# Two weight units used unsplit in fp32, two-group K and V units, 512-column V fills, and a new order of the early DMAs and fills

**Trace summary.** One profiled execution on the slowest core, in us unless ns is written; L12 is line 12 of the kernel. 1 busy time (PEld: TensorE's weight loads), 2 busy tenths in 40 slices (PEclk: granted clock), 3 DMA queues, 4 the chain that ended last, 5 costly groups with the idle time before them and its releaser, 6 DMA issues.

```text
span 222.7 us, 4383 instructions; the slowest of 8 cores (219.0 to 222.7 us)
## 1 busy us (share of the span) xinstructions
PE 201.2 (90%) x1709; PEld 189.2 (85%) x1709; DVE 142.3 (64%) x331; ACT 136.7 (61%) x274; POOL 105.6 (47%) x62
## 2 busy tenths in 40 slices
PE   1786986998998998999999999999999999988994
PEld 1674975997987997998898999997999999887993
DVE  3182976458889677899465565618577656547681
ACT  2338239735476836975669867788536988751830
POOL 4355745951404183499504456438950268126400
PEclk9966799699999999999999999999999999999999
DMA  5993899400493235386810623225371232000001
GB/s 114 182 305 131 149 349 274 176 3 0 88 377 103 80 109 191 118 227 195 271 43 1 191 96 113 78 97 188 116 245 38 79 113 79 0 3 0 1 3 47
DMA packets 8437, 27.70 MB, mean 124 GB/s; under 512 B 928, under 2 KB 2144, under 8 KB 8416
## 3 DMA queue, kind: packets, MB, share of 16 engines
q1 hardware_dynamic: 8368, 27.39, 40.8%
q10 hardware_dynamic: 48, 0.02, 0.0%
HBM read 27.13 MB, written 0.28 MB: 123 GB/s over the span
## 4 chain that ended last, share of the span: by engine, by line
PE 61%; DMA 12%; ACT 9%; DVE 7%; POOL 5%; issue 2%; SPq 2%; DVEq 0%; ACTq 0%
PE fill L254 28%; PE acc L254 14%; PE C L993 7%; DMA heads<-in_cT 5%; DMA stage<-in_w_units 5%; POOL ring_lo L471 4%; PE S L972 4%; ACT ring_hi L516 3%; PE C L922 2%; PE fill L930 2%; ACT scores L557 2%; PE PT L982 1%; PE PT L910 1%; DVE z L661 1%; DMA bv_scratch<-bv_raw 1%
## 5 line engine op out<-in xcount | busy, mean ns | idle before, releaser
L471 POOL TENSOR_TENSOR ring_lo<-stage,ring_hi 128x1024 fp32r<-128x1024 f32 x39 | 94.4, 2435 | 91.4 <-ACT ring_hi L516 91.3
L516 ACT ACTIVATE ring_hi<-stage 128x1024 fp32r<-128x1024 f32 x44 | 45.8, 1062 | 11.2 <-DMA stage<-in_w_units 11.1
L254 PE MATMUL fill<-hT_hi,ring_hi 128*128 128x256 f32 x108 | 32.6, 306 | 3.2 <-POOL ring_lo L471 2.5
L254 PE MATMUL fill<-hT_hi,ring_lo 128*128 128x256 f32 x108 | 30.5, 287 | 0.0
L254 PE MATMUL fill<-hT_lo,ring_hi 128*128 128x256 f32 x108 | 29.1, 292 | 0.0
L777 DVE SCALAR_TENSOR_TENSOR ctxT_lo<-C,small_sb,ctxT_hi 128x256 fp32r<-128x256 f32 x32 | 14.0, 479 | 18.9 <-ACT ctxT_hi L595 18.9
L254 PEld LDWEIGHTS fill<-hT_hi,ring_hi 128*128 128x128 f32 x108 | 21.1, 196 | 5.0 <-POOL ring_lo L471 2.7
L574 ACT ACTIVATE kT_early<-fill,bk_rel 128x256 f32<-128x256 f32 x28 | 11.7, 471 | 18.2 <-PE fill L254 18.2
L254 PEld LDWEIGHTS fill<-hT_hi,ring_lo 128*128 128x128 f32 x108 | 21.2, 196 | 0.0
L254 PE MATMUL fill<-ring_hi,c_hi 128*128 128x256 f32 x68 | 20.8, 306 | 0.0
L254 PEld LDWEIGHTS fill<-hT_lo,ring_hi 128*128 128x128 f32 x108 | 20.2, 195 | 0.3
(11 more groups left out here) (109 smaller groups left out, 493.4 us busy)
## 6 DMA issues: line engine op xcount, KB each, us to landing
stage<-in_w_units SPq DMA_DIRECT2D x44, 512.0 KB, 4.3
bv_rel<-bv_scratch SPq DMA_DIRECT2D x4, 512.0 KB, 6.1
rows_sb<-in_rows SPq DMA_DIRECT2D x1, 896.0 KB, 12.8
x_sb<-in_x SPq DMA_DIRECT2D x1, 256.0 KB, 2.7
heads<-in_cT SPq DMA_DIRECT2D x1, 256.0 KB, 11.9
out<-x_sb SPq DMA_DIRECT2D x2, 128.0 KB, 1.8
small_sb<-in_small SPq DMA_DIRECT2D x1, 188.0 KB, 3.7
masks<-in_masks SPq DMA_DIRECT2D x1, 160.0 KB, 10.7
```

Of the source, the lines that this page charges most:

```text
L254: done = pe.matmul(out, weights(a, part), moving(b, part), start=(first and n == 0), stop=(last and n == len(products) - 1))
L471: pool.tensor_tensor(lo[:, :], raw(key[0])[:, :], hi[:, :].bitcast(F32), ALU.subtract).then_inc(unit_lo[False].sem, 1)
L516: act.activation(unit(u)[0][:, :], raw(u)[:, :], ACT.Copy).then_inc(unit_hi.sem, 1)
```

**Starting point.**

| what | before |
|---|---|
| median of 3 runs | 226.01 us (224.54 to 226.05) |
| the profiled execution's own time / its span | 224.49 us / 222.7 us |
| PE, PEld busy | 201.2 us (90%), 189.2 us (85%) |
| DVE, ACT, POOL busy | 142.3 us (64%), 136.7 us (61%), 105.6 us (47%) |
| chain that ended last, by engine | PE 61%, DMA 12%, ACT 9%, DVE 7%, POOL 5%, issue 2%, SPq 2% |
| longest waits of PE | for the load of small_sb 5.0 us, for ring_lo 2.5 us, for q 2.2 us |
| mean granted clock of the eight cores | 0.969 to 0.992 |

**Task.**

```python
# layer 0: H = 256, 16 heads of 16; self attention with a mask, cross attention on the context, MLP
ln_out = layernorm(x, ln1_s, ln1_b); q, k, v = split(ln_out @ w_qkv + b_qkv, 3)
x = x + attention(q, k, v, ltor_mask) @ w_ao + b_ao
q = layernorm(x, ln2_s, ln2_b) @ w_q + b_q; k, v = split(ctx @ w_kv + b_kv, 2)
x = x + attention(q, k, v, cross_mask) @ w_co + b_co
x = x + gelu(layernorm(x, ln3_s, ln3_b) @ w1 + b1) @ w2 + b2
# layer 1: 16 heads of 128; twice a wide cross attention on the same context, then an MLP
for i in (1, 2):
    h = layernorm(x)
    qh, kh, vh = h @ wq[i] + bq[i], ctx @ wk[i] + bk[i], ctx @ wv[i] + bv[i]   # 256 -> 16 heads x 128
    kh, vh = concat(kh, bias_k[i]), concat(vh, bias_v[i])                      # one more key
    x = x + softmax(qh @ kh.T / sqrt(128)) @ vh @ wo[i] + bo[i]
x = x + gelu(layernorm(x) @ w_fc1 + b_fc1) @ w_fc2 + b_fc2
```

**Modification.** The units ("self", "qk") and ("k", 0), the first two that are used, are not split: TensorE reads them from their stage buffers in plain fp32, against the normalised x (kept in z) and the raw context. 42 units are split instead of 44. K units and V units replace the mixed ones, each with two groups; a V fill is one block of 128 tokens against 512 columns. The warm matmuls read a zeroed tile, so that they don't wait for a load, and there are 24 in place of 21 ahead of K0. The subtraction and the store of the V bias rows come before the first normalisation; their reloads are 8 of 256 KB in three buffers in place of 4 of 512 KB in two. The context is loaded ahead of the second unit, the bias rows of all layers behind the sixth. The split of the context moves from ahead of K0 to behind Q0. The fills are placed anew: 11 in place of 7 up to the second normalisation, 28 in place of 26 before the second wide layer, 32 in all as before. K and V slots hold 14 groups instead of 12.

```diff
 CTX_SLOTS = 2
-KV_SLOTS = 12
+KV_SLOTS = 14
...
-BV_CHUNK = 4
+BV_SLOTS = 3
+GROUPS = LAYERS * PAIRS // 2
...
-    s = norm_steps(0) + [("set_up",), ("K0", SELF), ("Q0", SELF), ("mask",), ("bias_rows",)]
+    s = [("stats", 0), ("bias_rows",), ("z", 0), ("turn", 0), ("set_up",), ("K0", SELF), ("Q0", SELF), ("mask",)]
...
 FILLS_BEFORE = {
-    ("T0", SELF, 0): 1, ("O0", SELF, 0): 1, ("E0", SELF, 2): 1, ("O0", SELF, 3): 1, ("out0", SELF): 1, ("z", 1): 2,
-    ("Q0", CROSS): 1, ("E0", CROSS, 0): 1, ("T0", CROSS, 0): 2, ("O0", CROSS, 2): 1, ("O0", CROSS, 3): 1,
-    ("ctx0", CROSS, 1): 1, ("out0", CROSS): 1, ("stats", 2): 1, ("turn", 2): 1, ("up", 0, 0): 1, ("z", 3): 2,
-    ("turn", 3): 1, ("Q", 0): 1, ("T", 0): 2, ("N", 7): 1, ("out", 7): 1, ("turn", 4): 2, ("Q", 8): 1, ("T", 8): 2,
+    ("S0", SELF, 0): 2, ("T0", SELF, 0): 1, ("O0", SELF, 0): 1, ("T0", SELF, 1): 1, ("E0", SELF, 2): 1, ("T0", SELF, 2): 1,
+    ("O0", SELF, 3): 1, ("out0", SELF): 1, ("z", 1): 2,
+    ("Q0", CROSS): 1, ("E0", CROSS, 0): 1, ("T0", CROSS, 0): 2, ("O0", CROSS, 3): 1,
+    ("ctx0", CROSS, 1): 1, ("out0", CROSS): 1, ("stats", 2): 2, ("turn", 2): 1, ("z", 3): 2,
+    ("turn", 3): 1, ("T", 0): 2, ("N", 7): 1, ("out", 7): 1, ("turn", 4): 1, ("Q", 8): 1, ("T", 8): 1,
     ("PV", 9): 1,
 }
-V_FIRST = {2, 7, 10, 15}
 
 SPLITS_BEFORE = {
-    ("z", 0): 2, ("E0", SELF, 0): 2, ("E0", SELF, 1): 1, ("T0", SELF, 1): 1, ("O0", SELF, 1): 1, ("T0", SELF, 3): 1,
+    ("mask",): 1, ("E0", SELF, 0): 2, ("E0", SELF, 1): 1, ("T0", SELF, 1): 1, ("O0", SELF, 1): 1, ("T0", SELF, 3): 1,
     ("O0", SELF, 3): 2, ("S0", CROSS, 0): 1, ("E0", CROSS, 1): 1, ("T0", CROSS, 3): 1, ("O0", CROSS, 3): 1,
     ("ctx0", CROSS, 1): 2, ("up", 0, 0): 1, ("up", 0, 2): 1, ("down", 0, 0): 1, ("up", 0, 3): 1, ("down", 0, 1): 1,
     ("down", 0, 2): 1, ("turn", 3): 2, ("T", 1): 1, ("out", 0): 1, ("T", 3): 1, ("out", 2): 1, ("N", 5): 1, ("T", 6): 1,
     ("out", 6): 1, ("PV", 7): 1, ("z", 4): 3, ("turn", 4): 1, ("T", 9): 1, ("S", 11): 1, ("T", 11): 1, ("T", 12): 1,
-    ("S", 13): 1, ("T", 14): 1, ("stats", 5): 1, ("up", 1, 0): 1,
+    ("S", 13): 1, ("T", 14): 1, ("stats", 5): 1,
 }
-LO_BY_DVE = {("kv", 8), ("w2", 0, 0), ("kv", 9), ("kv", 11), ("qo", 12)}
+LO_BY_DVE = {("k", 4), ("w2", 0, 0), ("v", 4), ("k", 5), ("qo", 12)}
+
+RAW = (("self", "qk"), ("k", 0))
 
 SINGLES_BEFORE = {
-    ("split_c",): ("K0", SELF), ("K0", CROSS): ("ctx0", SELF, 1), ("V0", SELF): ("T0", SELF, 0),
+    ("split_c",): ("mask",), ("K0", CROSS): ("ctx0", SELF, 1), ("V0", SELF): ("T0", SELF, 0),
     ("V0", CROSS): ("S0", CROSS, 0),
 }
 
 WARM_BEFORE = {
-    ("turn", 0): 13, ("K0", SELF): 8, ("turn", 5): 23, ("up", 1, 0): 9,
+    ("turn", 0): 21, ("K0", SELF): 3, ("turn", 5): 23, ("up", 1, 0): 9,
 }
 
...
-USES.update({("kv", g): (("V", g), ("K", g)) if g in V_FIRST else (("K", g), ("V", g)) for g in range(LAYERS * PAIRS)})
+USES.update({("k", i): (("K", 2 * i), ("K", 2 * i + 1)) for i in range(GROUPS)})
+USES.update({("v", i): (("V", i, 0), ("V", i, 1)) for i in range(GROUPS)})
...
-    fills = [st for g in range(LAYERS * PAIRS) for st in USES["kv", g]]
+    fills = list(USES["k", 0])
+    for i in range(GROUPS):
...
     units = sorted(USES, key=lambda u: whole.index(USES[u][0]))
-    s = placed(whole, [("split", u) for u in units], SPLITS_BEFORE)
...
-        bv_rel = [sb(f"bv_rel_{n}", [P, BV_CHUNK * 2 * HD1]) for n in range(2)]
+        bv_rel = [sb(f"bv_rel_{n}", [P, 4 * HD1]) for n in range(BV_SLOTS)]
...
         @block.sync
         def _(sp):
             def load_unit(n):
-                if n >= STAGES:
+                if n >= STAGES and UNITS[n - STAGES] in RAW:
...
             sp.dma_start(x[:, :, :], dram["x"].rearrange("(t p) d -> p t d", p=P)).then_inc(x_loaded, DMA)
+            sp.dma_start(bv_raw[:, :, :], dram["bv_xv"]).then_inc(bv_loaded, DMA)
             sp.dma_start(small[:, :], dram["small"]).then_inc(small_loaded, DMA)
             load_unit(0)
+            sp.dma_start(c_raw[:, :, :], dram["cT"].rearrange("(k p) t -> p k t", p=P)).then_inc(c_loaded, DMA)
             load_unit(1)
+            sp.dma_start(masks[:, :], dram["masks"]).then_inc(masks_loaded, DMA)
+            load_unit(2)
+            load_unit(3)
             sp.dma_start(rows[:, 0, :], dram["rows"][0:D].partition_broadcast(P)).then_inc(first_row_loaded, DMA)
-            sp.dma_start(masks[:, :], dram["masks"]).then_inc(masks_loaded, DMA)
-            sp.dma_start(c_raw[:, :, :], dram["cT"].rearrange("(k p) t -> p k t", p=P)).then_inc(c_loaded, DMA)
-            load_unit(2)
-            sp.dma_start(bv_raw[:, :, :], dram["bv_xv"]).then_inc(bv_loaded, DMA)
-            sp.dma_start(rows[:, 1:, :].rearrange("p r d -> p (r d)"), dram["rows"][D:].partition_broadcast(P)).then_inc(rows_loaded, DMA)
-            load_unit(3)
             load_bias_rows(0)
             load_unit(4)
             load_unit(5)
-            load_bias_rows(1)
-            chunk = 2
+            sp.dma_start(rows[:, 1:, :].rearrange("p r d -> p (r d)"), dram["rows"][D:].partition_broadcast(P)).then_inc(rows_loaded, DMA)
             for n in range(6, len(UNITS)):
                 load_unit(n)
-                if chunk < LAYERS * PAIRS // BV_CHUNK and UNITS[n] == ("kv", chunk * BV_CHUNK - 1):
-                    load_bias_rows(chunk)
-                    chunk += 1
+                if UNITS[n][0] == "v" and UNITS[n][1] >= 1:
+                    load_bias_rows(UNITS[n][1])
...
-                elif kind == "turn" and key[0] == 0:
+                elif st == ("O0", SELF, QUADS - 1):
...
                     n = UNITS.index(u)
                     act.wait_ge(unit_loaded[n % STAGES], (n // STAGES + 1) * DMA)
-                    if n >= RING:
-
-                        wait_used(act, UNITS[n - RING])
+                    m = HALVED.index(u)
+                    if m >= RING:
+
+                        wait_used(act, HALVED[m - RING])
...
-                        dve.tensor_scalar(filled(st + (p,))[:, T:2 * T], filled(st + (p,))[:, 0:T], col(f"ln{n}_s", p), col(f"ln{n}_b", p),
+                        whole = first_h(p) if n == 0 else filled(st + (p,))[:, T:2 * T]
+                        dve.tensor_scalar(whole, filled(st + (p,))[:, 0:T], col(f"ln{n}_s", p), col(f"ln{n}_b", p),
...
+                    if t == 0:
+                        dve.wait_ge(bv_rel_loaded[i % BV_SLOTS], (i // BV_SLOTS + 1) * DMA)
                     dve.wait_ge(full.sem, full.after(st))
-                    dve.tensor_tensor(v[g % KV_SLOTS][:, :, :], filled(st)[:, :].rearrange("p (t n) -> p t n", t=NT),
-                                      bias.unsqueeze(1).to_broadcast([P, NT, 2 * HD1]), ALU.add).then_inc(dve_took.sem, 1)
+                    dve.tensor_tensor(v[i % (KV_SLOTS // 2)][:, t, :], filled(st)[:, :], bv_rel[i % BV_SLOTS][:, :], ALU.add).then_inc(dve_took.sem, 1)
...
+            dve.memset(blank[:, :], 0.0).then_inc(blank_set, 1)
...
+            def raw_columns(to, src, u, first):
+
+                for j in range(KD):
+                    last = pe.matmul(to, raw(u)[:, j * BANK + first:j * BANK + first + P], src(j), start=(j == 0), stop=(j == KD - 1))
+                return last
+
+            def raw_wait(u):
+
+                n = UNITS.index(u)
+                pe.wait_ge(unit_loaded[n % STAGES], (n // STAGES + 1) * DMA)
...
                 if kind == "warm":
 
                     if st == named("warm")[0]:
-                        pe.wait_ge(small_loaded, DMA)
+                        pe.wait_ge(blank_set, 1)
                     for _ in range(key[1]):
-                        pe.transpose(PT[:, 0:P], const("ident"), const("ident"))
+                        pe.matmul(PT[:, 0:P], blank[:, :], blank[:, :], start=True, stop=True)
...
+                    if u in RAW:
+                        raw_wait(u)
+                        pe.wait_ge(h_done.sem, h_done.after(("turn", 0, 0)))
+                        for p in range(KD):
+                            fill_free(st + (p,))
+                            raw_columns(filled(st + (p,))[:, 0:T], first_h, u, (D if kind == "K0" else 0) + p * P).then_inc(full.sem, 1)
+                        return
...
+                    u = ("k", g // 2) if kind == "K" else ("qo", g)
+                    head = g % 2 * 2 * HD1 if kind == "K" else 0
+                    if u in RAW:
+                        raw_wait(u)
+                        pe.wait_ge(c_loaded, DMA)
+                        for odd in range(2):
+                            last = raw_columns(filled(st)[:, odd * T:(odd + 1) * T], lambda j: c_raw[:, j, :], u, head + odd * HD1)
+                        last.then_inc(full.sem, 1)
+                        return
...
-                    if key[0] in V_FIRST:
-                        pe.wait_ge(c_lo.sem, c_lo.after("c"))
-                        lo_wait(pe, ("kv", key[0]))
-                    tokens(st, c, ("kv", key[0]), D).then_inc(full.sem, 1)
+                    i, t = key
+                    w = unit(("v", i))
```

(48 more changed lines are left out.)

28 lines of the change are left out of this document (15 added, 13 removed).

**Effect.** Run time went up by 6.1%.

| what | before | after |
|---|---|---|
| median (lowest to highest) | 225.41 us, 4 runs (224.54 to 226.05) | 238.51 us, 4 runs (238.35 to 240.26) |
| profiled execution's own time / span | 224.49 us / 222.7 us | 238.35 us / 236.5 us |
| ratio of times, 95% interval | 1 | 1.061 [1.052, 1.069] |

A forecast was written before the change was run, and what follows sets the result against it. TensorE was taken to set the pace from about 25 us, with waits and a low clock before. Gains of 2.8 + 2.9 + 2.2 + 1.0 + 1.0 = 9.9 us less 3 us left 6.9 us: 219.0 us, range 215.0 to 223.0 us.

The forecast's parts named there:

- earlier scores: At the start, before the self attention: first scores start near 16.5 us instead of 19.26 us, 2.8 us earlier.
- two fills done in a wait: Before the first scores: two K fills bridge TensorE's wait for ScalarE, 2.9 us of fills done.
- the clock: In the early stretch where the clock was 0.54: TensorE stays busy, the clock is high, 2.2 us of 4.74 us returns.
- the loads: Early stretches: storing the V bias early fills the DMA hole and later loads no longer starve TensorE, 1 us returns.
- V matmuls: In the V fills: 96 fewer matmuls, each costing 0.118 us where 256 columns are 0.107 us, save 1.0 us.
- one charge: Later stretches: four fills (5.7 us) that hid latency there leave; 3 us is taken back from the gain.
- The prediction's own rival: Low clock during fp32 products, early lead shrinks to 4 us, later stretches lose 5.7 us: 227.7 us; slower by over 1%: 0.04.
- The steps ahead: Ahead of the first scores: K0 can start near 8.7 us instead of 11.97 us, and Q0 end near 13 us.
- Price of an unsplit product: At the start: 256 columns in plain fp32 take 0.43 us at full clock; sixteen unsplit products add about 1.2 us.

**Why the prediction was wrong.**

Forecast was 219.0 us (215 to 223), that is 6.9 us faster; it became 238.5 us, 13 us slower. The sum had five gains (2.8 us for earlier scores, 2.9 for two fills done in a wait, 2.2 for the clock, 1.0 for the loads, 1.0 for V matmuls) and one charge, 3 us for four fills that leave later stretches.

**Main cause: the regrouped K and V weights with the tables of fills, splits and subtractions that came with them, not the start.** With the start alone changed (one unit unsplit, new early loads and order, mixed units and old tables) the kernel took 222.2 us, 3.3 us less than the kernel before beside it; with the rest of the change on top it took 238.5 us. So the rest costs 16.3 us. It holds the regrouping and its tables, and also the place of GpSimd's bias add and the warm matmuls on zeros at the end.

- **6.9 of the 16.3 us are three placements on side engines and in the tail.** With VectorE's subtractions at their old places in the order, GpSimd's bias add ahead of its subtractions, and half as many warm matmuls at the end, the kernel took 231.6 us against 238.5 us beside it. The subtractions alone gave 3 to 5 us (235.4 us, ratio 1.039 against 1.061): five subtractions, 11.84 us, stood ahead of the 1.07 us on GpSimd that the fourth normalisation needs, and a subtraction of 2.33 us stood in VectorE's chain at the fifth. The warm matmuls alone gave 1.3 us. The bias add was not moved alone; the first add waited 1.99 us for it. None of this is in the prediction; it counted fills on TensorE only, and passed over the new keys in the table of subtractions.
- **9.4 us are left, and they are located but not explained to the end.** Between the kernel with the start alone (core 3, span 219.4 us) and the one with three placements repaired (core 1, 229.7 us) the stretches differ by 2.4 us up to the first scores, 4.4 in the cross attention, 2.0 at the fourth normalisation and 1.4 at the fifth, together 10.2 of 10.3 us. The 4.4 us of the cross attention are the low clock (0.57 from 70 to 78 us) and, behind it, a subtraction on VectorE that took 2.88 us beside GpSimd's where it took 1.31 us on cores that kept the clock and 22.2 us for the stretch. The 1.4 us at the fifth normalisation are a low clock (0.84) that comes with a fill missing there: with it back the clock stayed at 1.00 and the stretch took 9.4 us in place of 10.8. With one of the fills back ahead of the first wide scores the clock at the fourth normalisation rose from 0.75 to 0.89 and the stretch fell from 12.9 to 11.8 us. Yet moving two fills back, from the start or from the self attention, made other stretches longer by more (234.5 us both times). Moving two without repairing the placements gave 238.9 us.
- **What no run separates:** the second unsplit unit, the 512-column V fills, the smaller reloads of the bias rows, the two more slots, and the regrouping with every fill at its old place. So whether the regrouped units lose time by themselves stays open.

**The step that failed: that TensorE sets the pace from about 25 us on, so that four fills could leave the later stretches for a charge of 3 us.** Two fills done early were booked as 2.9 us gained and the four that leave as 3 us lost, so the part behind the first add was to stay about as long as it was. It took 187.3 us where it had taken 173.1 us: 14.2 us more, with four fills fewer to do. TensorE was idle for 9.7 us more of it (18.6 against 8.9 us) and, at a lower clock, busy for 4.6 us more. Even with the three placements repaired, that part takes 3.1 us more than in the kernel with the start alone (177.3 against 174.2 us) on a core that keeps the clock in the cross attention, and 7.6 us more on one that loses it, although four fills, 5.7 us of TensorE time, have left it. At the start those four fills cost 2.3 us (the first add at 47.5 against 45.2 us), so 3.4 us of them did fit into waits there. In the stretches that they left, TensorE idled in their place: with no subtraction in VectorE's way, the one at the fifth normalisation takes 9.4 us with two fills, 9.4 us with one where the clock stays at 1.00, and 10.8 us with one where it falls to 0.84.

**The prediction's own rival pointed the right way and was too small.** It said that the later stretches lose all that the moved fills had hidden and named 227.7 us. It had no term for the low clock in those stretches nor for the side engines. From the first add on the granted clock of the slowest core is 0.87, 0.87, 0.89 and 0.73 in four stretches where it was 1.00. In three of them another core of that execution kept 1.00 and was 5 us faster. There the fp32r matmuls of 256 columns start 0.21 us apart, where they start 0.12 us apart at 1.00.

**The terms of the sum, one by one.**

- The first scores were expected at 16.5 us: they start at 19.9 us. With the two K fills (3.62 us) taken off, that is 16.3 us of other work, so the lead in work was there, but the prediction expected the fills to run while TensorE waited for ScalarE. In the kernel with the start alone, which has no fills there, the scores start at 17.4 us and the wait they were to bridge is 1.1 us. The steps ahead were optimistic too: K0 was to start near 8.7 us and starts at 11.2. The transposes of z stand behind the warm matmuls until 7.99 us, though z is ready at 7.12; ScalarE's table load of 1.28 us, which used to run ahead of the first split, is now on the path, and TensorE waits 1.97 us for z.
- Clock, 2.2 us: as predicted it is 1.00 from 18 to 24 us (0.54 before), and the eight score matmul records take 1.89 us in place of 3.78. It is low during K0 and Q0 instead (0.68 from 11.2 to 16.6 us).
- Loads that no longer starve TensorE, 1.0 us: the DMA share rose from 0.33 to 0.94 from 18 to 24 us, and TensorE's idle time in the 16 us behind fell from 2.75 to 1.10 us. That is 1.65 us against 1.0, but more fills stand there too, and their share in it is not separated.
- Half as many V matmuls, 1.0 us: 512-column ones start 0.23 us apart, and six from 89.93 us end at 91.32 us, 1.39 us, where twelve of 256 columns take 1.43. That is 0.04 us for each of the 16 groups, 0.6 us in all, not 1.0.
- Price of an unsplit product: 0.43 us were expected at the full clock; the 16 records of the K fills, 8 products, take 3.62 us, 0.45 each. Right.
- Not in the sum: the warm matmuls on zeros cost twice the transposes they replace (5.29 against 2.67 us for 23), and at the end z was ready at 218.11 us but they ran until 219.5.

**What to carry to other kernels.**

Filler work that stands in a wait is free where it stands; moved to the front it costs what doesn't fit into waits there (here 2.3 of 5.7 us), and the wait it leaves doesn't shrink and may lower the clock behind it. When units of work are regrouped, every table that is keyed by unit (who subtracts, who splits, who empties a buffer, what stands next to a normalisation) moves with them: list, for each short operation that the main engine waits for, what is queued ahead of it on its own engine before and after. Measure the parts of such a change alone first: here one part was a gain of 3.3 us, hidden under a loss of 16.3.

**What was not expected of the hardware.**

- **Cores of one execution, with one program, differ in clock.** In the run with three placements repaired, cores 0 and 1 were granted 1.00 and 0.57 from 70 to 78 us, behind two us in which TensorE was busy for 0.66 and 0.87 us; the time is that of the slowest core, and all four runs of this kernel took 231.4 to 231.7 us. Warm matmuls put in that spot did not help (0.57 again, 73 to 81 us).
- **A third level of granted clock.** In some stretches, on the chips of the experiments, the granted clock was 0.81 with TensorE nearly always busy. In the kernel with the start alone changed, the stretch at the fourth normalisation was 10.9 us long at 0.81 where it took 9.9 us at 1.00. Windows of the kernel with the subtractions in their old places, core 7:

```profile
16.00:20.00 4.00, 4.00 (x20) 3.54 (x19) 0.00 (x0) 3.29 (x8) 3.11 (x2) 1.00 0.86 80
20.00:32.00 12.00, 10.95 (x68) 9.90 (x67) 9.47 (x18) 7.07 (x12) 8.69 (x5) 0.81 1.00 276
```

  The Trainium skill, page "TensorE: Matmul & The Clock Gate", section "Seeing it yourself", describes a peak-current limiter that takes a die to 13/16 (81.2%) of the clock; the 0.81 here agrees with that level.
- **A subtraction on VectorE costs twice as much beside GpSimd's.** In the changed kernel the same 128 x 1024 subtraction took 1.23 us at 60.68 us with GpSimd idle and 2.33 us at 164.86 us, inside three of GpSimd's (8.00 us from 163.73). Who pays differs from core to core: with three placements repaired, either VectorE's took 1.3 us and GpSimd's two 5.7 us, or VectorE's took 2.9 to 3.4 us and GpSimd's two 4.7 us. The Trainium skill, page "SBUF — State Buffer", section "Who interferes with whom", says that only a port pair shared by VectorE and GpSimd contends, and that it is held as an exclusive lock; these rows agree that one of the two engines is held up by the other.
- **The table load costs what the page says, without the rest.** In the changed kernel it took 1.28 us at 8.56 us, and ScalarE's next operation started at 9.86 us, 0.02 us behind its end. The Trainium skill, page "ScalarE: Activation LUTs", section "What ACT_TABLE_LOAD costs", gives about 1.283 us for the load, which agrees, and about 1.38 us more for a drain, which does not show in this trace.
